# The final gated sum of a transformer kernel: formed by GpSimd inside the odd local layers, in place of a part of its own

### What is the reference?

```python
x = x + gb * experts(h)                    # end of block 0; all of x is [8, 512, 128] float32
h = layernorm(x) * (1 + ca) + sa           # block 1
x = x + ga * attention(h)                  # x_mid of the kernel
h = layernorm(x) * (1 + cb) + sb           # first x_work of the kernel
for i in range(6):                         # DEPTH local layers, windows of 32 tokens, 16 heads of 64
    h = attn_layer(shift_tokens(h), Wqkv[i], q_scale[i], k_scale[i], Wo[i]) + h
    h = ffn_layer(shift_tokens(h), ln_g[i], ln_b[i], W1[i], b1[i], W2[i], b2[i]) + h
return x + gb * h                          # the final gated sum: x_mid + gate * x_work
```

### What was edited?

The gated sum of a batch is formed by GpSimd (`form`) in the odd layers. For the batches 0 to 6 it stands in the first slot (tile 2) of the following pass, between that slot's multiplications and additions; for batch 7 it stands at the end of its own pass. It is done in all three odd layers; the last one's values stay in `out`. SyncE loads the batch of `x_mid` before the pass, and stores `XF` to `out` after the pass's other transfers. The gate's rows are loaded at the start of the local layers. `last_sum` is gone, its code block too.

```diff
+    G3 = sb("G3", [128, NB, D])
+    XM = sb("XM", [128, TT, D])
+    XF = sb("XF", [128, TT, D])
+    c["xf"] = Count(sem("out_formed"), 2, 2)
 ...
 # sync_program of local_layers
+        sp.dma_start(G3[:], dr["rows"][3:4].broadcast_to([128, NB, D])).then_inc(s_tab, 16)
 ...
+        def load_middle(n, b):
+            wait(sp, "xf", n - 1)
+            alone(sp)
+            sp.dma_start(XM[:], batch(xmid, b)).then_inc(s_xm, 16)
+
+        def store_final(n, b):
+            wait(sp, "xf", n)
+            sp.wait_ge(s_out, (n + 1) * 16)
+            alone(sp)
+            sp.dma_start(batch(final, b), XF[:]).then_inc(s_out, 16)
 ...
-                with sp.Fori(0, nbatch - 1) as b:
+                with sp.Fori(0, nbatch) as b:
+                    if par:
+                        load_middle(lp * nbatch + b, b)
                     body(lp * (2 * nbatch) + (b + par * nbatch), b)
-                body(lp * (2 * nbatch) + (nbatch - 1 + par * nbatch), nbatch - 1)
+                    if par:
+                        store_final(lp * nbatch + b, b)
 ...
 # gpsimd_program of local_layers
-        def slot(it, t):
+        def slot(it, t, late=None):
             scale(it, t + 1, 0)
             scale(it, t + 1, 1)
+            if late:
+                form(*late)
             rotate(it, t + 2, 1)
             rotate(it, t + 2, 0)
 ...
-        def body(it, xp, par, ahead):
+        def body(it, xp, par, ahead, n, b):
+            late = (it - 1, n - 1, b - 1) if par and b else None
             for t in (2, 3, 4):
-                slot(it, t)
+                slot(it, t, late if t == 2 else None)
             last_slot(it, par)
+            if par and b == nbatch - 1:
+                form(it, n, b)
+
+        def form(it, n, b):
+            wait(pool, "xo", it)
+            pool.wait_ge(s_out, (n + 1) * 16)
+            alone(pool)
+            pool.tensor_tensor(XF[:], XO[:], G3[:, b:b + 1, :].broadcast_to([128, TT, D]), ALU.mult).then_inc(done("xf"), 1)
+            wait(pool, "xf", n, 1)
+            pool.wait_ge(s_xm, (n + 1) * 16)
+            alone(pool)
+            pool.tensor_tensor(XF[:], XF[:], XM[:], ALU.add).then_inc(done("xf"), 1)
 ...
-def last_sum(sb, sem, dr, x_mid, x_work, out):
 ...
-    def sync_program(sp):
-        sp.dma_start(G3[:], dr["rows"][3:4].broadcast_to([128, NB, D])).then_inc(s_in, 16)
-        for b in range(NB):
-            sp.dma_start(XM[:, b], batch(x_mid, b)).then_inc(s_in, 16)
-            sp.dma_start(XW[:, b], batch(x_work, b)).then_inc(s_in, 16)
-        for b in range(NB):
-            sp.wait_ge(s_s, b + 1)
-            sp.dma_start(batch(out, b), XM[:, b]).then_inc(s_o, 16)
-        sp.wait_ge(s_o, 16 * NB)
-
-    def vector_program(ve):
-        ve.wait_ge(s_in, 16 * (2 * NB + 1))
-        for b in range(NB):
-            ve.tensor_tensor(XW[:, b], XW[:, b], G3[:, b:b + 1, :].broadcast_to([128, TT, D]), ALU.mult).then_inc(s_p, 1)
-        for b in range(NB):
-            ve.wait_ge(s_p, b + 1)
-            ve.tensor_tensor(XM[:, b], XM[:, b], XW[:, b], ALU.add).then_inc(s_s, 1)
```

More of the change, by code:

```diff
@@ L828, in blocks, with local_layers @@
     return dict(sync=sync_program, tensor=tensor_program, scalar=scalar_program, vector=vector_program, gpsimd=gpsimd_program)
-def local_layers(sb, sem, s_alone, dr, ident, identb, psum, x_out, nlayers, nbatch):
+def local_layers(sb, sem, s_alone, dr, ident, identb, psum, x_out, x_mid, out, nlayers, nbatch):
     PS = psum
@@ L922, in local_layers @@
         c[name] = Count(sem(f"i_{name}"), per, 2 * per)
+    c["xf"] = Count(sem("out_formed"), 2, 2)
+    s_xm = sem("x_mid_loaded")
+    s_out = sem("out_stored")
     s_rope = Count(sem("rope_scaled"), 1)
@@ L955, in layers @@
                 for b in range(nbatch - 1):
-                    body(lp * (2 * nbatch) + (b + par * nbatch), b % 2, par, par)
+                    body(lp * (2 * nbatch) + (b + par * nbatch), b % 2, par, par, lp * nbatch + b, b)
                 next_weights(lp, par)
                 alone(eng)
-                body(lp * (2 * nbatch) + (nbatch - 1 + par * nbatch), (nbatch - 1) % 2, par, 1 - par)
+                body(lp * (2 * nbatch) + (nbatch - 1 + par * nbatch), (nbatch - 1) % 2, par, 1 - par, lp * nbatch + (nbatch - 1), nbatch - 1)
     def weights_loaded(eng, lp, par):
@@ L968, in local_layers @@
     xout = x_out.rearrange("b (t p) d -> b p t d", p=128)
+    xmid = x_mid.rearrange("b (t p) d -> b p t d", p=128)
+    final = out.rearrange("b (t p) d -> b p t d", p=128)
     def sync_program(sp):
@@ L1012, in shifted_residual @@
                 sp.dma_start(XL[0:1, j + 1, 64:128], XRES[127:128, j, 64:128]).then_inc(s_sh, 16)
+        def load_middle(n, b):
[7 more added lines that the diff above has]
+            sp.dma_start(batch(final, b), XF[:]).then_inc(s_out, 16)
+        sp.sem_inc(s_out, 16)
         sp.sem_inc(s_st, 16 * (nbatch - 1))
@@ L1067, in sync_program @@
         sp.wait_ge(s_w[0], 16 * NW * (nlayers // 2 + 1))
+        sp.wait_ge(s_xm, 16 * (nlayers // 2 * nbatch))
+        sp.wait_ge(s_out, 16 * (nlayers // 2 * nbatch + 1))
     def tensor_program(pe):
@@ L1072, in tensor_program @@
         pe.wait_ge(s_fill, NFILL)
-        pe.wait_ge(s_tab, 32)
+        pe.wait_ge(s_tab, 48)
         def transpose_x(it):
@@ L1596, in gpsimd_program @@
     def gpsimd_program(pool):
-        credits(pool, "ad nr xb rstd")
+        credits(pool, "ad nr xb rstd xf")
         fills = [(MHALF[:], -0.5), (XS[0][64:128, 0:1], 0.0), (XS[1][64:128, 0:1], 0.0), (XL[0:1, 0, 64:128], 0.0), (ONE[:], 1.0), (VA[:, 0, :], 0.0), (KT[:, :, 0:WIN], 0.0)]
@@ L1655, in next_weights, with body @@
             scaled_tables(1 - par)
-        def body(it, xp, par, ahead):
+        def body(it, xp, par, ahead, n, b):
+            late = (it - 1, n - 1, b - 1) if par and b else None
             for t in (2, 3, 4):
-                slot(it, t)
+                slot(it, t, late if t == 2 else None)
             last_slot(it, par)
+            if par and b == nbatch - 1:
[9 more added lines that the diff above has]
+            pool.tensor_tensor(XF[:], XF[:], XM[:], ALU.add).then_inc(done("xf"), 1)
         pool.wait_ge(s_w[0], 16 * NW)
-        pool.wait_ge(s_tab, 32)
+        pool.wait_ge(s_tab, 48)
         scaled_tables(0)
@@ L1677, in local_layers @@
                 gpsimd=gpsimd_program)
-def last_sum(sb, sem, dr, x_mid, x_work, out):
[L1682 to L1689, removed]
-    def sync_program(sp):
-        sp.dma_start(G3[:], dr["rows"][3:4].broadcast_to([128, NB, D])).then_inc(s_in, 16)
-        for b in range(NB):
-            sp.dma_start(XM[:, b], batch(x_mid, b)).then_inc(s_in, 16)
-            sp.dma_start(XW[:, b], batch(x_work, b)).then_inc(s_in, 16)
-        for b in range(NB):
-            sp.wait_ge(s_s, b + 1)
-            sp.dma_start(batch(out, b), XM[:, b]).then_inc(s_o, 16)
-        sp.wait_ge(s_o, 16 * NB)
-    def vector_program(ve):
-        ve.wait_ge(s_in, 16 * (2 * NB + 1))
-        for b in range(NB):
-            ve.tensor_tensor(XW[:, b], XW[:, b], G3[:, b:b + 1, :].broadcast_to([128, TT, D]), ALU.mult).then_inc(s_p, 1)
-        for b in range(NB):
-            ve.wait_ge(s_p, b + 1)
-            ve.tensor_tensor(XM[:, b], XM[:, b], XW[:, b], ALU.add).then_inc(s_s, 1)
-    return dict(sync=sync_program, vector=vector_program)
 def program(nc, dr, x, out):
@@ L1766, in program @@
         with ExitStack() as stack:
-            q = local_layers(allocator(stack, "l_"), sem, s_alone, dr, ident[:], identb[:], psum, x_work, DEPTH, NB)
+            q = local_layers(allocator(stack, "l_"), sem, s_alone, dr, ident[:], identb[:], psum, x_work, x_mid, out, DEPTH, NB)
             block = stack.enter_context(nc.Block())
@@ L1788, in _ @@
                 q["gpsimd"](pool)
[L1790 to L1800, removed]
 def rope_tables():
```

### What does the profiler show before the change?

How to read it: one execution, slowest core, us unless ns; L and a number is a source line. 1 busy time by engine, 2 the same in 40 slices (tenths; PEclk the granted TensorE clock), 3 DMA queues, 4 the chain that set the end, 5 groups by cost and what they waited for, 6 DMA issues and landing times. The chain is left out here.

```text
span 5525.5 us, 180956 instructions
## 1 busy us (share of the span) xinstructions
PE 4958.8 (90%) x73215; PEld 3067.8 (56%) x73410; DVE 4190.1 (76%) x8123; ACT 3239.5 (59%) x4468; POOL 1905.3 (34%) x1114
## 2 busy tenths in 40 slices
PE   5888888887888869999999999999999999999996
PEld 2344443444444336666666666666666666666664
DVE  4565665666566558888888888888888888888886
ACT  2354453644445346666666666666666666666664
POOL 0000000000000025555545554555445455555453
PEclk9899898988999889999999999999999999999998
DMA  2000000000000012122221221222121211222113
GB/s 100 3 7 1 7 6 3 6 3 7 3 5 6 3 49 71 45 48 48 69 48 45 48 67 44 48 48 69 44 48 48 66 46 47 48 69 48 45 47 86
DMA packets 222879, 213.62 MB, mean 39 GB/s; under 512 B 78027, under 2 KB 190942, under 8 KB 220494
## 3 DMA queue, kind: packets, MB, share of 16 engines
q1 hardware_dynamic: 222030, 201.62, 14.4%
HBM read 67.20 MB, written 18.94 MB: 16 GB/s over the span
## 5 line engine op out<-in xcount | busy, mean ns | idle before, releaser
L1615 POOL TENSOR_TENSOR l_ROT<-l_ROT,l_T 128x1024 f32<-128x1024 f32 x392 | 920.4, 2364 | 1332.7 <-DVE l_T L1438 1332.7
L1621 POOL TENSOR_TENSOR l_ROT<-l_ROT,l_RN 128x1024 f32<-128x1024 f32 x390 | 734.1, 1904 | 298.5 <-ACT l_RN L1353 289.4
L503 ACT ACTIVATE b_PR<-b_SPO,b_NB 128x128 f32<-128x128 f32 (+3 forms) x1024 | 555.1, 560 | 290.9 <-DVE b_NB L625 266.8
L625 DVE CUSTOM_DVE_ANT_0 b_SPO<-banks,b_BIAS 128x128 f32<-128x128 f32 (+3 forms) x1024 | 489.1, 486 | 226.1 <-PE banks L354 137.1
L1304 ACT ACT_TABLE_LOAD x437 | 560.7, 1283 | 12.4 <-issue 4.6
L1429 DVE TENSOR_TENSOR l_ROT<-banks,l_ROPE 128x1024 f32<-128x1024 f32 x392 | 470.3, 1200 | 127.1 <-ACT l_SQ L1314 127.1
L1438 DVE TENSOR_TENSOR l_T<-banks,l_ROPE 128x512 f32<-128x512 f32 x784 | 500.5, 680 | 0.0
L365 PE MATMUL banks<-w_ident,b_PR 128*128 128x128 f32 x2560 | 447.0, 291 | 37.1 <-ACT b_PR L503 37.1
L365 PEld LDWEIGHTS banks<-w_ident,b_PR 128*128 128x128 f32 x2560 | 274.0, 141 | 363.5 <-DVE b_PT L225 116.8
L1444 DVE TENSOR_REDUCE l_SS<-l_SQ 128x16 f32<-128x1024 f32 x392 | 473.7, 1209 | 0.0
L808 POOL TENSOR_SCALAR b_QM<-b_QF,b_HM 128x512 f32<-128x512 f32 x64 | 44.4, 696 | 1188.6 <-ACT b_QF L495 860.2
(11 more groups left out here) (195 smaller groups left out, 9691.4 us busy)
## 6 DMA issues: line engine op xcount, KB each, us to landing
l_VB<-l_VA SPq DMA_DIRECT2D x784, 128.0 KB, 2.3
l_XA<-scratch_x_work SPq DMA_DIRECT2D x51, 256.0 KB, 3.0
l_XR<-scratch_x_work SPq DMA_DIRECT2D x49, 256.0 KB, 3.5
scratch_x_work<-l_XO SPq DMA_DIRECT2D x48, 256.0 KB, 2.3
l_WQKV<-in_Wqkv SPq DMA_DIRECT2D x7, 1536.0 KB
l_XL<-l_XRES SPq DMA_DIRECT2D x193, 32.0 KB
l_XL<-l_XRES SPq DMA_DIRECT2D x193, 31.8 KB
b_PT<-scratch_ebrow SPq DMA_DIRECT2D x4, 1024.0 KB, 9.4
```

The lines of the kernel that those rows point to most:

```text
L503: act.activation(PR[u % NS][:, 0:n], SP_[u % NS][:, 0:n], ACT.Exp, bias=NBI[u % NS][:], scale=-1.0)\
L625: ve.tensor_tensor_reduce(out=SP_[u % NS][:, 0:n], in0=SC[u % NS][:, 0:n], in1=bias, scale=-1.0, scalar=3e38, op0=ALU.add, op1=ALU.min, ac ...
L1615: pool.tensor_tensor(x, x, T2[:, i, :], ALU.add).then_inc(done("ad"), 1)
L1621: pool.tensor_tensor(x, x, RN[:, LH * i:LH * i + LH].unsqueeze(2).broadcast_to([128, LH, LD]), ALU.mult).then_inc(done("nr"), 1)
```

### How fast was the old version?

| what | value |
|---|---|
| time, median of 3 runs | 5519.35 us (5516.76 to 5522.21) |
| the profiled execution, its own time | 5527.29 us |
| its span | 5525.5 us |
| TensorE matmul busy | 4958.8 us, 90% of the span |
| VectorE busy | 4190.1 us, 76% |
| ScalarE busy | 3239.5 us, 59% |
| GpSimd busy | 1905.3 us, 34% |
| last part, 5491.75 to 5510.80 us: data moved | 248 GB/s, no engine busy |
| last part, load of the gate's rows (512 KB), issue to landing | 4.3 us |
| store of a batch of 256 KB to `x_work`, issue to landing, median | 2.3 us |
| store of a batch of 256 KB to `out`, issue to landing, median | 3.5 us |

### What was expected?

Bounds: the unoverlapped 36.6 us at the end, and TensorE and VectorE pacing each other in the local layers. Saving 30.5 us less about 2 us for the gate's rows nets 28.5 us; forecast 5491.5 us, range 5486 to 5499 us.

### Faster or slower?

Run time stayed within half a per cent, down by 0.42%.

| | before | after |
|---|---|---|
| time, median of 5 runs each | 5522.21 us (5516.76 to 5523.19) | 5497.92 us (5491.71 to 5504.07) |
| span of the profiled execution | 5525.5 us | 5496.1 us |
| VectorE busy | 4190.1 us | 4180.1 us |
| GpSimd busy | 1905.3 us | 1964.1 us |
| DMA moved | 213.62 MB | 219.90 MB |

The ratio is 0.9958, with a 95% interval of 0.9943 to 0.9972: 24.3 us less by the medians, 0.4%. It lies near the upper end of the forecast range (5486 to 5499 us), 6.4 us above the predicted 5491.5 us.

The account below looks back on a forecast made before the run.

Parts of the forecast that it names:

- the first part: Program ahead of the local layers: the prediction's sum has no term for it, so its change counts as nothing.
- The end: Behind the last sum: 36.6 us replaced by two GpSimd operations, waits and one store, about 6 us; saves 30.5 us.
- The gate's rows: Start of the local layers: 512 KB loaded ahead of the first weights, for which every engine waits, costs about 2 us.
- The forms in the passes: Within the passes: 21 forms of 2.6 us each fit GpSimd's 8.3 us gap before its additions, so are free.
- Batch 7's form ahead of the multiplications: Pushes GpSimd's multiplications from 4708.6 to about 4713.7 us, about TensorE's turning; twice, perhaps a microsecond or two.
- The strongest way to the other side: SyncE's wait, transfers or SBUF sharing cost 1.7 us in 24 odd passes: 41 us lost, about 5532 us; slower 0.02.

### Why the prediction held where it did, and what it missed

**The main cause.** The kernel became faster, by 24.3 us in the first measurement (ratio 0.9958, 0.9943 to 0.9972), 21.2 us on a second chip and 25.5 us on a third, because the last part no longer stands behind the last sum. In the profiles the time from the last sum's start to the end fell from 37.3 to 6.7 us. With the last part put back behind the forms, that end grew to 39.9 us and the kernel took 5527.17 us, 36 to 39 us above three kernels without it on the same chip, and slower than before (5519.43 us there). The step of the prediction that failed is another one: it put the change of the first part at nothing, and in the profiles that part was 5 us longer. Below, each step is taken by itself.

**The end, forecast 30.5 us: held.** The prediction priced what stays there from two GpSimd operations of 1.27 us, 0.3 us for their waits, and 3.2 us from the last store's issue to the end. It came to 6 us, and the trace shows 6.0 us behind the last sum and a saving of 30.6 and 30.4 us in two pairs of profiles. Two of the terms were off by almost half a microsecond each and cancelled, which is luck: the waits took 0.7 us (0.26 ahead of the first operation, 0.21 between the two, 0.24 ahead of the store), and the store 2.7 us, from its issue at 5493.35 us to the end at 5496.1 us, of which it took 2.3 us to land. Nearly half of what stays is this one store. In the same trace a copy of 128 KB from one tile to another took 2.3 us to land as well, in the median, so half the data would not have made it much shorter. The Trainium skill, "DMA: Bandwidth & Descriptors", section "Anatomy of one DMA", puts the fixed cost of a transfer issued by way of GpSimd at about 2.0 us, most of it the receipt of the write. This store goes by SyncE's queue, so the figure is for another path; the 2.3 us of 256 KB are near it.

**The gate's rows, forecast 2 us: held.** They load ahead of the first weights, for which every engine waits. The start was 1.3 and 2.6 us longer in two pairs of profiles; with the rows loaded behind the weights it fell by 1.6 us on the same chip, and GpSimd's first wait from 14.3 to 12.4 us. Over eleven profiles the start took 147.4 to 150.3 us with the rows ahead of the weights and 145.9 to 146.9 us without. The medians on the same chip, 5502.91 and 5500.43 us, agree in sign, but their intervals overlap.

**The forms in the passes, forecast free: held.** They were to fit into 8.3 us that GpSimd waits for VectorE. With 21 of the 24 forms and their transfers left out, the kernel took 5490.82 us, against 5488.13 and 5489.21 us for two kernels with all of them on the same chip; the stretch from the first to the last sum was 3332.7 against 3333.6 and 3334.2 us. In the two pairs of profiles of before and after, the 21 passes with a form in them differ by -0.3 and +0.1 us each in the mean. Done six times over, the form cost 5.2 us a pass: 17.2 us of work overran the gap by 9 us, and about 4 us of that were taken up by slack behind it. So GpSimd's 8.3 us were truly free. The store of the formed batch and the next load of `x_mid` were issued 5.0 and 6.1 us after the sum's start, against some 4.4 us forecast, and no cost of theirs shows either.

**Batch 7's form ahead of the multiplications, forecast a microsecond or two for two of them: no cost shows.** The sum of 28.5 us left this out; the stated 5491.5 us has 0.6 us for it, as 28.5 us off the 5519.35 us before would be 5490.9 us. The forecast took it that TensorE turns these tiles just when the delayed multiplications end. At the turn from one layer to the next it comes later than in other passes (11.0 to 12.5 us after the sum's start in two profiles of the kernel before, against 6.1 us). The changed kernel's timelines of VectorE, GpSimd and TensorE's weight loads at one turn:

```profile
3214.24 0.68 DVE L1546 TENSOR_TENSOR l_XO<-banks,l_XB 128x512 f32<-128x512 f32 x1
...
3215.19 1.26 POOL L1698 TENSOR_TENSOR l_XF<-l_XO,l_G 128x512 f32<-128x512 f32 x1 [8.49 <-DVE l_XO L1546]
3216.65 1.26 POOL L1702 TENSOR_TENSOR l_XF<-l_XF,l_XM 128x512 f32<-128x512 f32 x1 [0.20 <-POOL l_XF L1698]
3220.60 3.76 POOL L1647 TENSOR_TENSOR l_ROT<-l_ROT,l_RN 128x1024 f32<-128x1024 f32 x2 [2.69 <-issue]
...
3226.76 0.91 PEld L1137 LDWEIGHTS banks<-w_ident,l_ROT 128*128 128x128 f32 x8
```

The multiplications end at 3224.4 us, and the first of the two tiles is turned at 3226.8 us. At all 16 such turns of the eight profiles with one form of batch 7 there, each multiplication ended at least 1.4 us ahead of its turning. The passes over the two turns were 1.3 and 0.4 us longer than before in one pair of profiles, and 1.1 us shorter and 0.6 us longer in the other. In the other passes, too, the form ahead of the multiplications was free: that kernel took 5488.13 us, no more than those beside it, and TensorE turned the queries 6.08 us after the sum's start in both orders, 0.5 us behind the first multiplication's end.

**The step that failed: the first part, put at nothing.** The prediction's sum has no term for what stands ahead of the local layers, and gives no reason; the change touches no line of it. In the profiles of one chip it ended at 1999.0 us before and 2004.1 us after (1998.5 and 2003.5 us in the first pair). Nearly all of it arises before 165 us. Before and after, the first matrix products of TensorE's timeline:

```profile
27.46 2.70 PE L299 MATMUL banks<-b_SIL,b_WM 128*128 128x8 f32 x12 [27.46 <-DVE b_SIL L567]
30.09 2.73 PE L302 MATMUL banks<-b_WM,b_SIL 128*8 128x384 f32 x4
32.75 1.67 PE L299 MATMUL banks<-b_SIL,b_WM 128*128 128x8 f32 x12
34.35 1.46 PE L302 MATMUL banks<-b_WM,b_SIL 128*8 128x384 f32 x4
```

```profile
28.30 2.70 PE L299 MATMUL banks<-b_SIL,b_WM 128*128 128x8 f32 x12 [28.30 <-DVE b_SIL L567]
30.93 2.73 PE L302 MATMUL banks<-b_WM,b_SIL 128*8 128x384 f32 x4
33.59 2.73 PE L299 MATMUL banks<-b_SIL,b_WM 128*128 128x8 f32 x12
36.25 2.73 PE L302 MATMUL banks<-b_WM,b_SIL 128*8 128x384 f32 x4
```

The inputs landed 0.8 us later, and the second half of the products took 5.5 in place of 3.1 us: 3.2 of the 5 us. About one more is there by 91 us, after two further groups of products (17.67 in place of 17.01 us, and 5.75 in place of 5.43 us). Eleven profiles fall into two groups by this: three had the short second half (both of the kernel before, and the variant without the 21 forms), eight the long one (the changed kernel three times, and five of its variants). TensorE began at 27.46 to 27.59 us in the three and at 27.61 to 29.72 us in the eight. So the long first part came with every profile that has all 24 forms and with none that lacks the 21. If it were chance, three short ones of eleven would fall on just these three once in 165 times; but no instruction of that part differs, the earliest of the eight began only 0.02 us behind the last of the three, and no kernel showed both kinds in its one to three profiles. On the chip where two kernels with all forms gained 31.3 and 30.2 us in the timed runs, more than forecast, the profiled execution, with its long first part, was the longest of the four of each, so the 5 us need not be in every execution. Whether the change or chance makes the first part longer, and what moves the landing of the first inputs, stays open. The Trainium skill, "TensorE: Matmul & The Clock Gate", section "Part 1: The HAM clock gate", says that the point at which TensorE's clock rises varies between runs of the same kernel. By that rule the first part's 5 us would be chance, which the split by kernels neither shows nor excludes; the factor of nearly two between 2.73 and 1.46 us agrees with a step between the two levels, but the granted clock of the record, 1.00 in both stretches, doesn't show it.

**Putting it together.** On one chip the spans differ by +5.1 us in the first part, +2.6 at the start, -0.4 in the stretch of the sums and -30.4 at the end: 23.0 us less, against 28.5 us forecast. The missing 5 us are the first part. The stretch of the sums had differed by -5.0 us in the first pair of profiles; it was 3333 to 3334 us for four kernels on one chip and 3342.5 to 3343.7 us for three on another, on each chip with all the forms and without most or all of them, so that this term goes with the chip or the execution and not with the change. The strongest way to the other side, 1.7 us lost in each of 24 passes, did not come about: nothing could be seen per pass.

### What carries over to other kernels?

A short part of its own behind the last real work costs its whole length, however little it computes: here 36.6 us for 9.7 us of arithmetic. Before moving such work into an engine's idle time, read two numbers: how long the engine waits at that place, and how far ahead of its reader the work behind it ends; here 8.3 and about 4 us. One form of 2.8 us was free and six of 17.2 us were not; that all that fits into the sum of both is free is an estimate from these two. An effect of 5 us in 5,500 can be a chip's or an execution's, so profile the kernel before and the changed one on the same chip, stage by stage, before explaining it.

### What was not expected of the hardware?

- The same stretch took 3333 to 3334 us in four kernels on one chip and 3342.5 to 3343.7 us in three on another, at a granted clock of 1.00 in the long middle of the program. One of these kernels, with the gate's rows loaded late, ran on both (3334.2 and 3343.7 us), and the kernel before took 5519.43 us (median of 13) and 5528.40 us (median of 9) there. Kernels timed on different chips cannot be compared at the level of 0.2%.
- The first part is about 5 us longer or shorter by whether the second half of TensorE's first products takes 5.5 or 3.1 us, and a start 0.02 us later (27.61 instead of 27.59 us, in another kernel) was on the long side.
- A tiny VectorE operation can last until GpSimd's running one ends. On 128x32 elements it took 0.17 us beside an idle GpSimd and 1.33 us beside its additions, before and after the change. GpSimd's and VectorE's timelines of the kernel before:

```profile
4647.03 4.69 POOL L1615 TENSOR_TENSOR l_ROT<-l_ROT,l_T 128x1024 f32<-128x1024 f32 x2 [8.33 <-DVE l_T L1438]
...
4648.12 1.33 DVE L1449 TENSOR_SCALAR l_SS<-l_SS 128x32 f32<-128x32 f32 x1
...
4702.81 0.17 DVE L1449 TENSOR_SCALAR l_SS<-l_SS 128x32 f32<-128x32 f32 x1
```

It ends at 4649.45 us, when the first of the two additions ends (4647.03 us and half of 4.69 us, 4649.4 us). With six forms it took 0.59 us in one pass and ended at 5334.96 us, when a form's multiplication ended (5334.92 us). The Trainium skill, "SBUF — State Buffer", section "SBUF: two separate sides", says that the port pair that VectorE and GpSimd share is an exclusive lock held for a whole instruction, and that the loser blocks. By that rule, which these two durations agree with, the forms could have blocked VectorE; at their place it runs reductions and products with one input in PSUM, whose durations (1.21 and 1.23 us) did not change.
